# Evacuating a chunk's last output group on VectorE after the first low parts of the next chunk

**Trace summary.** How to read it: one execution, slowest core, us unless ns; L and a number is a source line. 1 busy time by engine, 2 the same in 40 slices (tenths; PEclk the granted TensorE clock), 3 DMA queues, 4 the chain that set the end, 5 groups by cost and what they waited for, 6 DMA issues and landing times.

```text
span 700.3 us, 13665 instructions; the slowest of 8 cores (694.9 to 700.3 us)
## 1 busy us (share of the span) xinstructions
PE 611.7 (87%) x4744; PEld 586.5 (84%) x4744; DVE 475.9 (68%) x1010; ACT 438.0 (63%) x972; POOL 429.8 (61%) x484
## 2 busy tenths in 40 slices
PE   1057779999989999999989899999899999799698
PEld 1017778889989999999989899999889999699597
DVE  7992246668876567768775377768775577578766
ACT  2025647568876667678867566678766666288453
POOL 9512079946637489846466399646375699366355
PEclk9999989999999999999999999999999999899799
DMA  8619800020048620010067610100087300000023
GB/s 225 179 39 151 187 29 0 1 73 1 1 125 244 192 83 2 24 48 2 1 207 220 180 36 2 42 30 2 2 243 218 100 1 2 1 1 1 1 106 132
DMA packets 38213, 54.92 MB, mean 78 GB/s; under 512 B 15804, under 2 KB 27606, under 8 KB 37690
## 3 DMA queue, kind: packets, MB, share of 16 engines
q1 hardware_dynamic: 37810, 53.55, 27.4%
q0 software_dynamic: 336, 0.51, 0.4%
HBM read 37.11 MB, written 16.93 MB: 77 GB/s over the span
## 4 chain that ended last, share of the span: by engine, by line
PE 67%; DVE 12%; POOL 7%; DMA 6%; issue 3%; SPq 3%; ACT 2%; DVEq 0%; POOLq 0%
PE ps L919 10%; PE ps L845 6%; PE ps L846 5%; PE ps L847 5%; PE ps L770 5%; POOL x L518 5%; PE ps L807 4%; PE ps L812 4%; PE ps L808 4%; PE ps L809 4%; PE ps L830 4%; PE ps L894 3%; DMA x<-in_xt_dram 3%; PE ps L793 3%; PE ps L856 3%
## 5 line engine op out<-in xcount | busy, mean ns | idle before, releaser
L518 POOL TENSOR_TENSOR x<-x,turn 100x322 f32<-100x322 f32 x128 | 159.2, 1265 | 30.7 <-DVE turn L1200 22.5
L498 POOL TENSOR_TENSOR gates<-G,gates 64x256 fp32r<-64x256 f32 x168 | 119.6, 712 | 85.4 <-ACT gates L596 78.6
L544 POOL TENSOR_TENSOR parts<-turn,parts 128x400 fp32r<-128x400 f32 (+1 forms) x84 | 85.6, 1021 | 66.0 <-ACT parts L685 65.0
L1200 DVE TENSOR_TENSOR turn<-ps,turn 100x322 f32<-100x322 f32 x128 | 63.1, 494 | 72.3 <-ACT turn L605 66.5
L605 ACT ACTIVATE turn<-ps 100x322 f32<-100x322 f32 x128 | 56.1, 439 | 73.1 <-PE ps L812 72.9
L845 PE MATMUL ps<-gates,parts 128*100 128x256 f32 x324 | 96.3, 297 | 3.0 <-DVE parts L1218 1.7
L846 PE MATMUL ps<-gates,parts 128*100 128x256 f32 x324 | 92.0, 284 | 0.0
L847 PE MATMUL ps<-gates,parts 128*100 128x256 f32 x324 | 91.8, 283 | 0.0
L807 PE MATMUL ps<-Wh,parts 128*100 128x322 f32 x256 | 84.6, 330 | 4.4 <-DVE parts L1190 3.6
L1285 DVE TENSOR_TENSOR turn<-ps,w1c 128x400 f32<-128x400 f32 (+1 forms) x84 | 46.9, 558 | 53.3 <-PE ps L894 52.3
L812 PE MATMUL ps<-Wr,parts 101*100 101x322 f32 x256 | 81.2, 317 | 0.0
(11 more groups left out here) (144 smaller groups left out, 1580.8 us busy)
## 6 DMA issues: line engine op xcount, KB each, us to landing
out_dram<-turn SPq DMA_DIRECT2D x80, 200.0 KB, 2.8
xring<-in_xc_dram SPq DMA_DIRECT2D x30, 400.0 KB, 5.1
x<-in_xt_dram SPq DMA_DIRECT2D x60, 192.0 KB
x<-in_xt_dram SPq DMA_DIRECT2D x1, 2200.0 KB
x<-in_xt_dram SPq DMA_DIRECT2D x1, 1825.0 KB
toep<-kdram SPq DMA_DIRECT2D x8, 224.0 KB, 8.0
xring<-in_xc_dram SPq DMA_DIRECT2D x7, 200.0 KB, 5.7
G<-in_xc_dram SPq DMA_DIRECT2D x1, 1400.0 KB, 15.2
```

The source lines that it names most:

```text
L498: pool.tensor_tensor(gates[r, GL + at:GL + at + n, r], G[r, GP * g:GP * g + n, :], gates[r, GH + at:GH + at + n, r].bitcast(F32), ALU.subt ...
L518: pool.tensor_tensor(dst, dst, glu[s % 2][0:TK].rearrange("p c f -> p f c"), ALU.add).then_inc(residual_added, 1)
L544: pool.tensor_tensor(vl[:, g % VSLOTS, 0:n, :], vw[:, g % 2, 0:n, :], vh[:, g % VSLOTS, 0:n, :].bitcast(F32), ALU.subtract).then_inc(v_low ...
```

**Old kernel.**

| what | value |
|---|---|
| time, median of the runs (lowest) | 702.67 us (701.06) |
| the profiled execution: its time, its span | 702.73 us, 700.3 us (core 4, the slowest) |
| spans of the other cores | 694.9 to 699.8 us |
| busy share of the span | PE 87%, DVE 68%, ACT 63%, POOL 61% |
| chain that ended last | PE 67%, DVE 12%, POOL 7%, DMA 6% |

**Computes.**

```python
u = x.transpose(0, 3, 1, 2).reshape(b * t, c, f)          # b=8, c=64, f=161, t=400
y = _s4d(u, ...)                     # long convolution over c, gelu, Wout (161 -> 322), GLU
x = y.reshape(b, t, c, f).transpose(0, 2, 3, 1) + x
g = sigmoid(_conv2d(_layernorm(x, w0, b0), Wg, bg, 0))
x = _conv2d(x, Wi, bi, 0)
y = _conv2d(_layernorm(x * g, w1, b1), Wc, bc, 1)         # 3 taps along f, 64 -> 64 channels
return y
```

**Change tried.** The evacuation becomes a function, `evacuate(j, q)`. For the first three chunks the last group's evacuation (q = 20) is no longer issued at the end of the chunk; VectorE issues it in the next chunk's mixing loop at i = 1, behind the low parts of channel groups 0 and 1 and ahead of the GLU products. Its waits (the convolution, and the store three groups before) are the same. The last chunk keeps all its evacuations where they were.

```diff
+            def evacuate(j, q):
+                n = pairs_of(q)
+                dve.wait_ge(conv_done, NG * j + q + 1)
+                dve.wait_ge(out_stored[q % OSLOTS], stored(j, q // OSLOTS))
+                dve.tensor_tensor(oring[:, q % OSLOTS, 0:n, :],
+                                  ps[:, 4 + q % 2, 0:TK * n].rearrange("p (n t) -> p n t", n=n),
+                                  obias[:, GP * q:GP * q + n].unsqueeze(2).to_broadcast([P, n, TK]),
+                                  add).then_inc(out_evacuated, 1)
+
             def chunk(j, tail):
...
                     if i == 1:
+                        if j:
+                            evacuate(j - 1, NG - 1)
                         dve.wait_ge(out_stored[0], stored(j, 0))
...
-                    if g >= 3:
-                        q = g - 3
-                        n = pairs_of(q)
-                        dve.wait_ge(conv_done, NG * j + q + 1)
-                        dve.wait_ge(out_stored[q % OSLOTS], stored(j, q // OSLOTS))
-                        dve.tensor_tensor(oring[:, q % OSLOTS, 0:n, :],
-                                          ps[:, 4 + q % 2, 0:TK * n].rearrange("p (n t) -> p n t", n=n),
-                                          obias[:, GP * q:GP * q + n].unsqueeze(2).to_broadcast([P, n, TK]),
-                                          add).then_inc(out_evacuated, 1)
+                    if g >= 3 and (tail or g < NG + 2):
+                        evacuate(j, g - 3)
```

**Effect.** The kernel needs nearly the same time, 0.40% less.

The kernel after takes 700.58 us, against 703.19 us for the kernel before in the same comparison (medians of 19 runs each; lowest 698.09 and 701.06 us). The ratio is 0.9960, with a 95% interval of 0.9950 to 0.9971: faster by 0.4%, or 2.8 us by the ratio (the medians differ by 2.6 us). The ratio leaves out four runs, two of each kernel, that took 728.9 to 760.3 us in a slower state of the chip. The profiled execution took 699.35 us; its slowest core, core 6, has a span of 697.3 us, and the cores span 691.8 to 697.3 us.

The account below looks back on a forecast made before the run. PE at chunk ends, waiting for the low part behind a store wait, was taken as the limit. Core 4 gains about 3.5 us, about half reaches the slowest core: 702.7 - 1.8 = 700.9 us, between 697.8 and 703.4.

Parts of the forecast that it names:

- The forecast of the total: Whole kernel: 702.7 - 1.8 = 700.9 us, between 697.8 and 703.4; within 2% at chance 0.98.
- The stalls of core 4: Core 4's chunk ends: 1.7 us plus 1.7 us at the second, about 0.2 at the first, nothing at the third.
- The clock: Second chunk end, core 4: idle time cut in two short pieces, so the clock stays up, giving another 1.7 us.
- The store at the new place: Second chunk end, core 4: subgroup 1 waits for the landing until about 397.4, after subgroup 0 ends near 396.6.
- The price of the new place: Chunk ends with the store landed in time: evacuation holds up subgroup 1 and GLU products, about 0.3 us each.
- From one core to the metric: Slowest of eight cores: others within 0.5 to 2 us, so about half of core 4's 3.5 us is left, 1.8 us.
- The slower side: Three chunk ends: about 0.3 us lost at each, no stall of the slowest core removed: 703.6 us.

Follow-up runs that it names:

- second comparison of the two kernels: The unchanged kernel after, run once more against the kernel before: 700.73 us against 703.59 us, ratio 0.9952 (0.9938 to 0.9967).

**Why the prediction was right, and where it was off.**

**The main cause.** Before, the last evacuation of a chunk waited for the store of the group three before it, and VectorE issued the low part of the next chunk's first channel group behind that wait. So PE stood although its input was ready. The change puts the wait behind work that PE needs first, and the store lands meanwhile. At four of the 24 chunk ends PE had stood for 1.7 to 2.7 us, and there its granted clock over the next 6 us fell to 0.72 as well. Two runs show this. With the evacuation moved but the wait alone left at the chunk end, the kernel took 702.5 us against 703.07 us before, ratio 0.9996 (0.9983 to 1.0009): no gain clear of the noise, and on three cores the granted clock fell to 0.72 again. With nothing moved but the wait removed, by giving the last group an output tile of its own, it took 699.73 us, ratio 0.9949 (0.9929 to 0.9969): a gain no smaller than that of the change, as far as the intervals tell. The change itself gave 0.9960 (0.9950 to 0.9971), 700.58 us.

**The forecast of the total** was 700.9 us, within 697.8 to 703.4; it came at 700.58 us. That the total came within 0.3 us is in part luck: the forecast started from 702.67 us, and the kernel before took 703.19 us in the comparison. The gain was forecast at 1.8 us and came at 2.8 us. It was put together from what core 4 gains and from how much of that reaches the slowest core; the second was mis-sized.

**The stalls of core 4** were forecast to give 3.4 us at the second chunk end, 0.2 us at the first and nothing at the third. Counted from the last convolution matmul to the second GLU product, the three went from 8.68 to 5.13, from 5.15 to 4.89 and from 4.95 to 4.89 us: 3.55, 0.26 and 0.06 us. The sizes hold (3.87 us together; the forecast's terms add up to 3.6 us, where it says about 3.5), but inside the 3.4 us one part was somewhat too small and one too large, as the next two paragraphs say.

**The clock** was forecast to stay up at the second chunk end. Before, PE stood for 2.60 us and the granted clock over the next 6 us was 0.72, a mix of the 1.2 and 2.4 GHz levels; after, PE stood for 0.17 us and the clock was 1.00. The forecast took 1.7 us for it from the granted clock (0.28 x 6 us). Up to the second GLU product it was 1.5 us: from PE's first mixing matmul to that product core 4 took 4.65 us before, and cores 1 and 7, whose clock stayed at 1.00 at the same chunk end, 3.12 us. So 2.0 of the 3.55 us are the wait itself, forecast at 1.7. The Trainium skill, "TensorE: Matmul & The Clock Gate", "Part 1: The HAM clock gate", tells of a gate that halves the array's clock when PE has been little busy; this trace agrees, with a granted clock of 0.72 after the 2.60 us of idle time and of 1.00 where PE hardly stood.

**The store at the new place** was forecast to hold up subgroup 1 on core 4 by some 0.8 us, by the landing time of the trace before. It held it up by 0.2 us: the store landed 2.76 us after the last convolution matmul (3.14 us in the trace before), the evacuation started at 2.86 us, 0.22 us later than where nothing delays it, and PE waited 0.17 us. This is the part that the forecast had too pessimistic. In two traces of the kernel after four of 48 evacuations were delayed by their store, by 0.1 to 0.2 us, and none came later than 2.86 us. A later landing is possible, though: with the evacuation one step earlier it started at 3.10 and 3.17 us on two cores, as the store landed 3.0 and 3.1 us after the last convolution matmul. Whether the landings were milder after by chance is open.

**The price of the new place** was seen rightly as small: the evacuation behind the second low part delays the second GLU product by 0.17 us at a chunk end without a stall (4.89 us, against 4.72 with the evacuation one step earlier), while the stalls that it removes cost up to 4 us (8.68 against 4.72 us).

**From one core to the metric** is where the sum was off. Only half of core 4's gain was counted, 1.8 us, because other cores were close behind. But they had stalls of the same kind, and lost them too: in the traces the mean core gained 2.2 us over the three chunk ends (16.88 to 14.70 us), and the one with the most 3.9 us. The spans of all cores show the same over many executions: in the second comparison of the two kernels, over the 19 runs before and 11 after that its ratio uses, the mean of the eight cores' spans fell from 698.2 to 695.8 us, 2.4 us, and the longest span from 701.4 to 698.1 us, 3.3 us, so the slowest core stood 3.2 us above the mean core before and 2.3 us after. That the stalls themselves made a core the slowest fits the one trace of the kernel before, in which cores 0 and 4 had the largest sums, 18.59 and 18.78 us, and the longest spans, 699.8 and 700.3 us; the next two spans belong to cores with small sums (3 and 5, about 15.5 us), so other causes spread the cores as well. Measured for the slowest core is 2.8 us (2.0 to 3.5 us by the interval), about one and a half times the forecast.

**The slower side**, 0.3 us lost at each chunk end with no stall removed from the slowest core, needed landings in time before. There were next to none: at all 24 chunk ends of the trace before a store wait stood in front of the last evacuation, of 0.96 to 3.16 us at the second one, and only once did the first low part start as early as in the kernel after. There, on core 2 at the third chunk end, the second GLU product came 0.17 us later after the change, not 0.3 us.

**What to carry to other kernels.**

On an engine that runs in program order, ask of every wait what stands behind it: a 0.26 us copy with a wait for a store in front of it held back the operation that PE was waiting for. Put such an item at the latest place that its own consumer allows, or give it a buffer that needs no wait. Where all cores have the same stall in random sizes, count its mean for every core, and its large values for the slowest one (here 2.4 us for the mean span and 3.3 us for the longest). Don't discount one core's gain because other cores are close behind without asking what the change gives to those.

**What the runs showed that was not expected.**

- A store wait that is removed can expose the next one. With the last group in a tile of its own, the DMA queue issued the four input loads 1.3 us after the last convolution matmul (243.78 us, core 3) and the first GLU product then waited up to 2.6 us for the store of slot 0; such waits came on four of eight cores. In the kernel after, the queue is itself held behind the late evacuation, issues those loads only at 244.93 us on core 3, 3.3 us after the last convolution matmul, and no GLU product waited in its two traces. With the tile of its own and the loads held back by a semaphore until 2.75 us, the wait was left on one core (1.1 us), and the time was 700.05 us, ratio 0.9955, not told apart from the tile alone (0.9949). At the third chunk end, behind which no such loads follow, no GLU product waited for a store in any trace. That the loads delay the store is not shown beyond this.
- Another wait of the same kind stays in front of the low parts, in the kernel after too: the evacuation of group 19 waits for the store of group 16. With the last group in a tile of its own it took 2.3 and 2.4 us at one chunk end each of two cores, and the first low part came 0.9 and 1.0 us late. In two traces of the kernel after it delayed none.
- The clock fell after pauses of unequal length. Beside 2.60 us on core 4, an idle time of 1.71 us on core 6 at the same chunk end of the kernel before was followed by slow matmuls: its two first GLU products were 2.08 us apart, where 1.12 us is usual, and the granted clock over 6 us was 0.72. After 1.27 us, on core 1 there, it was 1.00. In the run with the wait put back, core 5 stood for 2.11 us, the distance stayed 1.12 us and the clock 1.00. So the length of the idle time alone did not decide it here.
